# Experts stage: gathered slots in place of scattered rows, the second matrix read in place, and small scan operations on other engines

**Profiler page.** The page is one execution under the profiler, slowest core; times in us unless marked ns, Lnnn a source line. Parts: engine busy times, 40 slices in busy tenths (PEclk is TensorE's granted clock), DMA queues, the critical chain, the costliest instruction groups (busy, mean ns, idle before and its releaser), DMA issues. The chain is left out here.

```text
span 675.6 us, 8497 instructions
## 1 busy us (share of the span) xinstructions
PE 516.0 (76%) x2606; PEld 414.0 (61%) x2606; DVE 419.6 (62%) x1036; ACT 232.8 (34%) x543; POOL 269.4 (40%) x268
## 2 busy tenths in 40 slices
PE   4956619999998999478899999469699761088850
PEld 2633207888886787356788888348598751088850
DVE  4539996898899885785444350669423374067647
ACT  2782501112212132344323542440366340034433
POOL 0005750877876678066141622230011034524433
PEclk9988858999999899689999999779899955579995
DMA  6000010000000000220000000650000100111122
GB/s 241 2 0 0 0 39 1 2 0 1 1 1 0 1 0 1 91 66 0 1 0 0 0 0 0 256 94 1 0 1 1 33 1 20 43 45 55 55 72 89
DMA packets 21700, 20.54 MB, mean 30 GB/s; under 512 B 4512, under 2 KB 18976, under 8 KB 21280
## 3 DMA queue, kind: packets, MB, share of 16 engines
q1 hardware_dynamic: 20384, 17.49, 8.6%
q0 software_dynamic: 1280, 2.63, 1.2%
HBM read 14.85 MB, written 5.26 MB: 30 GB/s over the span
## 5 line engine op out<-in xcount | busy, mean ns | idle before, releaser
L791 PE MATMUL terms_psum<-x_scaled,scores 128*128 128x256 f32 x512 | 117.0, 383 | 1.2 <-DVE terms L885 1.2
L791 PEld LDWEIGHTS terms_psum<-x_scaled,scores 128*128 128x128 f32 x512 | 96.2, 193 | 13.6 <-issue 1.4
L673 POOL TENSOR_TENSOR x_scaled<-x_heads,source_scale 128x512 f32<-128x512 f32 x62 | 67.0, 1112 | 8.3 <-PEq L136 8.3
L255 POOL TENSOR_TENSOR x_res<-x_res,layer_out 128x128 f32<-128x128 f32 x48 | 22.7, 504 | 106.6 <-ACT layer_out L248 106.6
L1038 PE MATMUL hidden_psum<-hidden_high,mlp_weights_high 128*128 128x512 f32 x128 | 51.0, 399 | 6.7 <-ACT gelu_out L1109 2.6
L1038 PE MATMUL hidden_psum<-hidden_low,mlp_weights_high 128*128 128x512 f32 x128 | 49.9, 390 | 0.0
L1038 PE MATMUL hidden_psum<-hidden_high,mlp_weights_low 128*128 128x512 f32 x128 | 49.9, 390 | 0.0
L1845 ACT ACTIVATE expert_hidden<-slot_up_psum,slot_vecs 128x128 f32<-128x128 f32 x96 | 27.4, 368 | 64.5 <-PE slot_up_psum L1808 64.5
L664 POOL TENSOR_TENSOR terms<-terms 128x768 f32<-128x768 f32 x15 | 27.2, 1814 | 51.3 <-DVE terms L858 51.3
L858 DVE TENSOR_TENSOR terms<-terms_psum,target_scale 128x768 f32<-128x768 f32 (+1 forms) x32 | 34.7, 1086 | 20.5 <-PE terms_psum L796 20.5
L673 DVE TENSOR_TENSOR x_scaled<-x_heads,scale_psum 128x512 f32<-128x512 f32 x75 | 46.0, 680 | 0.0
(11 more groups left out here) (285 smaller groups left out, 1205.2 us busy)
## 6 DMA issues: line engine op xcount, KB each, us to landing
expert_w<-in_ew1T SPq DMA_DIRECT2D x1, 2048.0 KB, 7.8
expert_w<-in_ew2T SPq DMA_DIRECT2D x1, 2048.0 KB, 12.2
slots<-clear_slots SPq DMA_DIRECT2D x1, 1548.0 KB, 10.3
slot_rows<-slots SPq DMA_DIRECT2D x24, 64.5 KB, 1.8
x_res<-in_L_attn_x SPq DMA_DIRECT2D x4, 256.0 KB, 4.0
level_mask<-in_level_masks SPq DMA_DIRECT2D x1, 1024.0 KB, 10.2
mlp_late_weights<-in_h1T SPq DMA_DIRECT2D x1, 1024.0 KB, 5.2
mlp_late_weights<-in_h2T SPq DMA_DIRECT2D x1, 1024.0 KB, 8.9
```

Source lines behind the costliest of these rows:

```text
L255: self.nc.gpsimd.tensor_tensor(self.x[:, c, :], self.x[:, c, :], self.ao[:, c, :], ALU.add).then_inc(self.sem("x_added"), 1)
L673: return engine.tensor_tensor(heads(xs[:, k, level, :]), heads(p.xb[:, c, :]), e, ALU.mult)
L791: nc.tensor.matmul(p_terms[:, l, :], gm[:, k, j, r, :], xs[:, k, j, r * DI:(r + 1) * DI], start=(n == 0), stop=(n == len(parts) - 1))
```

**Starting point.**

| | before |
|---|---|
| median of 3 runs | 676.81 us (676.5 to 677.88) |
| profiled execution | 677.49 us, its span 675.6 us |
| mean granted TensorE clock | 0.88 |
| PE busy | 516.0 us (76%) |
| PEld busy | 414.0 us (61%) |
| DVE busy | 419.6 us (62%) |
| ACT busy | 232.8 us (34%) |
| POOL busy | 269.4 us (40%) |
| DMA | 20.54 MB in 21700 packets |

**Computes.**

```
x = x + layernorm(scan(layernorm(x)));  x = x + layernorm(mlp(layernorm(x)))
x = x + layernorm(attention(layernorm(x)));  x = x + layernorm(experts(layernorm(x)))

def experts(x):                                # E, D, F = 8, 128, 512
    assign = argmax(x @ centroids.T, axis=1)   # one expert for each row
    xhat = (x - mean) * rsqrt(var + 1e-5)
    h = relu((xhat * ln_g[e] + ln_b[e]) @ w1[e].T + b1[e])
    y = x + h @ w2[e].T + b2[e]
    alpha = sigmoid(x @ centroids.T)[e]
    return alpha * y + (1 - alpha) * x
```

**Modification.** In the experts stage the rows are written in order to `rows` in HBM (SyncE, two halves; the scale of the payload is applied by ScalarE instead of GpSimd). The place of each row is split into slot and position; one-hot matrices of both (VectorE, float32r) are multiplied by 16 matmuls into a table that holds for every slot and position the number of its row, and, for places without a row, a spare number. Each of now 23 slots is gathered from `rows` by an indirect DMA on GpSimd, six slots ahead of its return; the loads on SyncE, the table `slots` and its clearing are gone. All 23 slots keep a buffer of their own. TensorE reads the second matrix directly from the resident weights at an address that it loads from `owner`; VectorE copies the first matrix only. The loops over slots are unrolled. The affinities stay in one PSUM bank without copies to SBUF, the normalised tile is written once, and the gate's operations come later in VectorE's order. In the scan four small VectorE operations go to ScalarE and two on GpSimd replace one of VectorE.

```diff
+USED = SL - 1
+AHEAD = 6
@@ scan, ScalarE
+                if c == 3:
+                    a.wait_ge(S("scales_in"), 64)
+                    p.link(a, nc.scalar.activation(p.half_s1[:], p.scales[:, 0, :], ACT.Copy, scale=0.5), "act_step")
+                    for m in range(FB):
+                        ins = nc.scalar.activation(p.s12[:, m:m + 1], p.half_s1[:, m:m + 1], ACT.Copy, scale=p.scales[:, 1, m:m + 1])
...
+                if c == HALF_DONE - 1:
+                    p.after(a, "c_squared", NT // 2 - 1)
+                    nc.scalar.activation(ss[:, p.half(0)], ss[:, p.half(0)], ACT.Identity, scale=LN_EPS / DI,
+                                         bias=p.bias[:, 3:4]).then_inc(S("c_eps"), 1)
@@ scan, VectorE
-            p.link(v, nc.vector.tensor_scalar(p.half_s1[:], p.scales[:, 0, :], 0.5, None, ALU.mult), "dve_step")
-            nc.vector.tensor_tensor(p.s12[:], p.half_s1[:], p.scales[:, 1, :], ALU.mult).then_inc(S("silu_scales"), 1)
-            mixer_eps(p, v, 0)
...
-            p.layer_factors(v, 0)
+            p.root_inverse(v, 0, "layer", p.rstd_o)
@@ scan, GpSimd
+                if c == HALF_DONE:
...
+                    p.link(g, nc.gpsimd.tensor_tensor(p.shift_o[:, half], p.mom[:, half, 0], p.rstd_o[:, half], ALU.mult), "pool_step")
+                    nc.gpsimd.tensor_scalar(p.shift_o[:, half], p.shift_o[:, half], -1.0, None, ALU.mult).then_inc(S("layer_stats"), 1)
@@ attention, SyncE and GpSimd
-                p.load(sp, "slots_cleared", p.slots.rearrange("(n p) d -> p n d", p=P), p.clear[:])
...
-                p.link(g, nc.gpsimd.memset(p.clear[:, :, 0:D], 0.0), "pool_step")
...
-                nc.gpsimd.tensor_copy(p.clear[:, :, D], p.route[:, slice(*ROUTE[4])]).then_inc(S("clear_set"), 1)
@@ experts, routing: SyncE
+                for n in range(2):
+                    sp.wait_ge(S("payload_set"), (n + 1) * NT // 2)
+                    p.load(sp, "rows_kept", p.rows.rearrange("(c p) d -> p c d", p=P)[:, p.half(n), :], pay[:, p.half(n), :])
@@ routing: TensorE
-                tile_pairs(t, body)
+                for c in range(NT):
+                    if c < NT - 1:
+                        turn(c + 1)
+                    t.wait_ge(S("f_xt_out"), c + 1)
+                    nc.tensor.matmul(aff[:, c, :], p.xt[:, c % 2, :], cent[:], start=True, stop=True).then_inc(S("f_multiplied"), 1)
...
+                t.wait_ge(S("tile_hot"), 1)
+                for c in range(NT):
+                    if c % 4 == 0:
+                        t.wait_ge(S("row_hot"), c // 4 + 1)
+                    ins = nc.tensor.matmul(pn[:, 0:2 * USED], row_hot[:, c, :], tile_hot[:, c, :, :].rearrange("p a q -> p (a q)"),
+                                           start=(c == 0), stop=(c == NT - 1))
@@ routing: ScalarE
+                for c in range(NT):
+                    a.wait_ge(S("f_normed"), c + 1)
+                    nc.scalar.activation(pay[:, c, :], x4[:, c, :], ACT.Copy, scale=ratio[:, c:c + 1]).then_inc(S("payload_set"), 1)
@@ routing: VectorE
-                    nc.vector.tensor_copy(tile(x4, c), p.xn[:, k, :]).then_inc(S("f_kept"), 1)
...
-                    nc.vector.tensor_copy(tile(aff, c), pa[:, k, 0:E]).then_inc(S("f_aff_out"), 1)
...
-                nc.vector.tensor_scalar(gate[:], top[:], -87.0, None, ALU.max).then_inc(S("aff_bounded"), 1)
...
+                nc.vector.tensor_scalar(gate[:], top[:], -87.0, None, ALU.max).then_inc(S("aff_bounded"), 1)
...
-                nc.vector.tensor_copy(slot[:], slot_f[:]).then_inc(S("slots_ready"), 1)
...
+                step(nc.vector.tensor_tensor(tile_hot[:, :, 1, :], tiles[:, 0:USED].unsqueeze(1).to_broadcast([P, NT, USED]),
+                                             per_row(slot_tile[:], USED), ALU.is_equal))
+                nc.vector.tensor_tensor(tile_hot[:, :, 0, :], tile_hot[:, :, 1, :], per_row(numbers, USED), ALU.mult).then_inc(S("tile_hot"), 1)
+                v.wait_ge(S("iota_out"), 1)
+                for n in range(4):
+                    some = slice(4 * n, 4 * n + 4)
+                    nc.vector.tensor_tensor(row_hot[:, some, :], row_iota[:].unsqueeze(1).to_broadcast([P, 4, P]),
+                                            per_row(slot_f[:, some], P), ALU.is_equal).then_inc(S("row_hot"), 1)
...
+                v.wait_ge(S("slots_numbered"), 1)
+                nc.vector.tensor_copy(take[:], pn[:, 0:USED]).then_inc(S("sources_ready"), 1)
+                step(nc.vector.scalar_tensor_tensor(spare[:], pn[:, USED:2 * USED], -1.0, spare[:], ALU.add, ALU.mult))
+                nc.vector.tensor_tensor(give[:], spare[:], pn[:, 0:USED], ALU.add).then_inc(S("targets_ready"), 1)
@@ routing: GpSimd
-                p.link(g, nc.gpsimd.tensor_tensor(pay[:, :, 0:D], x4[:], per_row(ratio[:], D), ALU.mult), "pool_step")
...
-                for c in range(NT):
-                    g.indirect_dma_start(p.slots, bass.IndirectOffsetOnAxis(ap=slot[:, c:c + 1], axis=0),
-                                         pay[:, c, :], None).then_inc(S("scattered"), 16)
-                g.wait_ge(S("scattered"), 16 * NT)
@@ slots: SyncE
-                    sp.dma_start(xs[:, q, :], p.slots.rearrange("(n p) d -> n p d", p=P)[bass.ds(n, 1), :, :].rearrange("n p d -> p (n d)")).then_inc(S(f"slot_in{q}"), 16)
@@ slots: TensorE
+                def expert(n):
+                    return t.value_load(owner[0:1, n:n + 1], min_val=0, max_val=E - 1)
...
                         ins = nc.tensor.matmul(pd[:, k, 0:D], hid[:, k, m * P:(m + 1) * P],
-                                               weights[:, q, 1, m * D:(m + 1) * D],
+                                               w2[:, bass.ds(FB * e + m, 1), :].rearrange("p a d -> p (a d)"),
                                                start=(m == 0), stop=(m == FB - 1))
@@ slots: VectorE
-                    nc.vector.tensor_copy(weights[:, q, 1, :], w2[:, bass.ds(FB * e, FB), :].rearrange("p m d -> p (m d)"))
...
-                    nc.vector.tensor_copy(tok[k][:], xs[:, q, D:D + 1]).then_inc(S("s_tokens"), 1)
@@ slots: GpSimd
+                g.wait_ge(S("rows_kept"), 32)
+                g.wait_ge(S("sources_ready"), 1)
+                for n in range(AHEAD):
+                    gathered(n)
+                g.wait_ge(S("targets_ready"), 1)
+                for n in range(USED):
                     p.after(g, "s_out", n)
-                    g.indirect_dma_start(p.routed, bass.IndirectOffsetOnAxis(ap=tok[n % 2][:], axis=0),
+                    g.indirect_dma_start(p.routed, bass.IndirectOffsetOnAxis(ap=give[:, n:n + 1], axis=0),
                                          ys[:, n % 2, :], None).then_inc(S(f"returned{n % 2}"), 16)
+                    if n < USED - AHEAD:
+                        gathered(n + AHEAD)
```

More of the change, by code:

```diff
@@ L331, in program @@
         p.route = p.sb(ctx, "route_consts", [P, ROUTE[-1][1]])
-        p.clear = p.sb(ctx, "clear_slots", [P, SL, D + 1])
-        p.slots = nc.dram_tensor("slots", (SL * P, D + 1), F32, kind="Internal").ap()
+        p.rows = nc.dram_tensor("rows", (T, D), F32, kind="Internal").ap()
         p.routed = nc.dram_tensor("routed", (T + SL * P, D), F32, kind="Internal").ap()
@@ L1557, in experts @@
         x4 = p.sb(s, "x4", [P, NT, D])
-        pay = p.sb(s, "payload", [P, NT, D + 1])
+        pay = p.sb(s, "payload", [P, NT, D])
         cent = p.cent
-        aff = p.sb(s, "affinity", [P, NT, E])
         gate = p.sb(s, "gate", [P, NT])
@@ L1569, in experts @@
         ends = p.sb(s, "expert_ends", [P, 6, E])
-        before = p.sb(s, "ends_before", [1, SL, E])
+        before = p.sb(s, "ends_before", [1, USED, E])
         slot_f = p.sb(s, "slot_float", [P, NT])
-        owner_f = p.sb(s, "owner_float", [1, SL])
-        slot = s.enter_context(nc.sbuf_tensor("slot", [P, NT], U32))
-        owner = s.enter_context(nc.sbuf_tensor("owner", [1, SL], I32))
+        slot_tile = p.sb(s, "slot_tile", [P, NT])
+        owner_f = p.sb(s, "owner_float", [1, USED])
+        owner = s.enter_context(nc.sbuf_tensor("owner", [1, USED], I32))
+        row_iota = p.sb(s, "row_numbers", [P, P])
+        row_hot = s.enter_context(nc.sbuf_tensor("row_hot", [P, NT, P], F32R))
+        tile_hot = s.enter_context(nc.sbuf_tensor("tile_hot", [P, NT, 2, USED], F32R))
+        spare = p.sb(s, "spare_numbers", [P, USED])
+        take = s.enter_context(nc.sbuf_tensor("slot_source", [P, USED], U32))
+        give = s.enter_context(nc.sbuf_tensor("slot_target", [P, USED], U32))
         vecs = p.sb(s, "expert_vecs", [P, E, D + 2 + FB])
-        upto, rank, tiles, numbers, _ = (p.route[:, lo:hi] for lo, hi in ROUTE)
+        upto, rank, tiles, numbers, unfilled = (p.route[:, lo:hi] for lo, hi in ROUTE)
         with ExitStack() as b:
             pt = p.ps(b, "e_xt_psum", [P, 2, 512])
-            pa = p.ps(b, "aff_psum", [P, 2, 512])
+            pa = p.ps(b, "aff_psum", [P, 512])
             pp = p.ps(b, "position_psum", [P, 512])
             pc = p.ps(b, "count_psum", [P, 512])
```

(141 more changed lines are left out.)

87 lines of the change are left out of this document (25 added, 62 removed).

**Forecast.** The prediction took GpSimd's indirect DMAs to bound the slot loop, at 2.55 us a slot. It summed 676.8 - 22.5 + 2 - 2.5 to about 653.5 us, said 653, range 645 to 662 us.

**Effect.** The edit saved 4.0% of the run time.

| | before | after |
|---|---|---|
| median | 677.35 us of 4 runs (676.5 to 678.48) | 650.35 us of 4 runs (648.66 to 652.45) |
| profiled execution | 677.49 us, span 675.6 us | 652.45 us, span 649.6 us |

The ratio is 0.9602, with a 95% interval of 0.9569 to 0.9635: 27 us faster.

A forecast was written before the change was run, and what follows sets the result against it.

The forecast's parts named there:

- this mechanism: Experts: the serial scatter before all slots goes; only the first gather precedes the first slot, others hide under earlier slots.
- The serial scatter goes: Experts, before the first slot: first indirect DMA near 566 us, first turn at 569.5 instead of 592.25, 22.5 us earlier.
- Routing nearly unchanged: Routing chain: about 5 us removed (gate operation, affinity and tile copies), about 5 us added (one-hot products, 16 small matmuls).
- GpSimd becomes the limit of the slot loop: Slot loop: one gather and one return cost 2.55 us of GpSimd a slot, more than 2.32 before.
- The loop loses 2 us: Slot loop: seventeen pairs cost 4 us extra, one slot fewer saves 2.3; net zero to 4 us lost, 2 likeliest.
- TensorE's address loads: Slot loop: address work for the second matrix costs up to 0.3 us a slot, hidden in part under GpSimd's pitch.
- 1 to 3 us from the scan and the clearing: Outside the slot loop: cleared slots and small scan operations were expected to gain 1 to 3 us.
- The sum: Whole kernel: 676.8 - 22.5 + 2 - 2.5, given as about 653.5 us and stated as 653.
- The first term: Forecast sum: the 22.5 us by which the first slot's turn was to come earlier.
- the other two: Forecast sum: 2 us lost over the slot loop, and 2.5 us gained elsewhere, from cleared slots and small scan operations.
- The other side: Slot loop: clock stays at half, a slot takes 4.6 us, kernel ends near 700 us; chance of slower 0.03.

**Why the prediction was right.**

The main cause of the measured outcome is the overlap of the indirect DMAs with the slots' work. Before, GpSimd scattered 16 tiles in front of all slots, and TensorE turned the first slot 25.05 us after the first of these DMAs; now it does so 2.95 us after the first gather, 22.1 of the 26.0 us between the spans of the two profiled executions. With all 23 gathers put in front of the first slot again and every other part of the change kept, the kernel took 676.55 us (one run) against 650.35 and 677.35 before.

The prediction had this mechanism and gave 653 us in a range of 645 to 662. Step by step:

- *The serial scatter goes: the first DMA starts near 566 us instead of 567.20, and the first slot is turned 3.5 us after it instead of 25.05, together 22.5 us earlier (22.75 by its own times).* The mechanism is right and the size nearly: from first DMA to first turn 22.1 us are gone. The first DMA starts at 564.10 us, for reasons that stand in the next points.
- *Routing nearly unchanged, 5 us removed and 5 us added.* Both sides too small, and the sum 1.2 us longer. The normalise and affinity part became 4.2 us shorter and the chain behind it 2.0 us, since the gate operation left it: its 2.02 us had ended together with a multiplication of GpSimd, and now it takes 0.17. The one-hot products added 6.4 us. A piece was not foreseen: the first gather, which stands in the next block of the program, starts 2.17 us after its table is cast, where the scatter in the same block needed 1.10 us. None of these pieces was tried by itself.
- *GpSimd becomes the limit of the slot loop at 2.55 us a slot.* Right: 2.61 us. With the gathers replaced by plain loads on another engine the returns came every 2.12 us and the kernel took 644.81 us.
- *The loop loses 2 us.* Mis-sized, and with the other sign: it gained 0.8 us. The 17 pairs cost 17 x (2.608 - 2.323) = 4.8 us, and one slot fewer counts 2.3, as foreseen. The term that was missing is the end: the last five returns, with no gathers between them, came every 1.79 us and gave 2.7 us. The first slot came through 0.6 us sooner, too. With the second matrix copied by VectorE again the last five took 11.7 us instead of 8.9, 2.33 us each as before the change, and the kernel 652.97 us. That 1.79 us is still less than the 2.12 us with plain loads is put down to a lead that the other engines gained while GpSimd was the limit; this was not tried.
- *TensorE's address loads cost up to 0.3 us a slot.* No run shows a cost: with them in place and no gathers the returns came every 2.12 us, less than the 2.32 before.
- *1 to 3 us from the scan and the clearing, 2.5 in the sum.* Too small: the experts began 4.3 us earlier. In the scan it was not the few operations' own work but their wait for GpSimd, 1.80, 1.25 and 1.57 us for 4 or 8 elements a row, which pushed two tiles from 10.1 to 12.9 and 13.0 us; put back alone they lengthened these tiles by 5.05 us and the kernel to 655.84 us. The clearing's memset delayed the attention's scores by 2.4 us when put back alone. Together that is over 7 us, of which 3 were given back: the MLP lost 1.6 us, beside a granted clock of 0.83 over 300 to 310 us where it had been full, and the attention's second half took 50.2 us instead of 48.7, beside a clock of 0.74 over 470 to 490 us instead of 0.91. Both losses are gone with the scan part put back, and the second also with the memset back, each time with the clock of before; what lowers the clock there stays open. How much of the scan's 5 us survives to the end stays open between 2.6 us (profiled executions) and 5.5 us (medians).
- *The sum.* 676.8 - 22.5 + 2 - 2.5 is 653.8, not 653.5. In its terms the traces gave 22.1 - 1.2 = 20.9, then 0.8 gained instead of 2 lost, and 4.3 instead of 2.5: 26.0 us where 23.0 were foreseen. The first term was 1.6 us too large, the other two 2.8 and 1.8 us too small. That they cancel in part is luck; the range doesn't hang on it, since the first term carries the result.
- *The other side, a clock that stays at half through the slot loop (700 us).* It did not happen: the clock from 567 to 629 us was 0.97.

**What to carry to other kernels.**

An indirect DMA of 128 rows took GpSimd 1.25 to 1.30 us from start to next start here, as a gather or as a scatter. So turn a scatter that all must wait for into gathers that each consumer waits for alone, and count the DMAs of the loop first: here two a slot made GpSimd the new limit, and work taken off other engines showed only after the last gather. Look at the longest durations of the smallest VectorE operations: one that takes ten times what its like take elsewhere, and ends when an operation of GpSimd ends, should be moved to ScalarE or to a moment when GpSimd is idle. Follow early gains to the end of the kernel before booking them; two fifths of what the steps before the experts gained was given back.

**What the runs showed of the hardware.**

- Some VectorE operations on 128x4 or 128x8 elements waited to the end of the operation that GpSimd had under way: 1.79, 1.25 and 1.57 us, each ending within 0.05 us of GpSimd's, against 0.16 us for one that fell between two. A tensor_scalar on 128x16 took 2.02 us the same way, while a reduction just before it (0.29 us) ran beside the same operation of GpSimd; a reciprocal on 128x8 took 0.18 us inside an operation of 1.81 us. In the changed kernel eight bn_aggr operations ran beside an operation of GpSimd in 0.64 us, and the addition behind them waited (timeline of both engines):

```profile
207.47 1.81 POOL L666 TENSOR_TENSOR terms<-terms 128x768 f32<-128x768 f32 x1 [2.02 <-DVE terms L870]
207.69 0.64 DVE L187 BATCH_NORM_AGGREGATE layer_moments<-layer_row_stats 128x2 f32<-128x6 f32 x8
208.37 0.93 DVE L190 TENSOR_TENSOR layer_moments<-layer_moments,layer_eps 128x8 f32<-128x8 f32 x1
```

  The Trainium skill, page "SBUF — State Buffer", section "Who interferes with whom", states this as a port pair that the two engines share and lock for a whole instruction, taken on VectorE's side by tensor_scalar in its fast mode and, against operations of GpSimd that read SBUF, by operations with two SBUF inputs. The traces agree, though they don't name the mode: the three tensor_scalar (1.79, 1.25 and 2.02 us) and the two operations with two SBUF inputs (1.57 and 0.93 us) waited, the reciprocal, the reduction and bn_aggr didn't.
- Indirect DMAs of 128 rows: gathers back to back had a pitch of 1.25 us ((570.56 - 565.56)/4), gathers and returns in turn 1.30 us. Both kept GpSimd busy for almost the same time, 995 ns (gathers) and 993 ns (returns).
- The granted clock of a later stretch changed with small shifts of work before it: 0.74 or 0.91 over the same 20 us (470 to 490), in kernels that differ by one memset of 2.66 us on GpSimd. It is the same in each of the seven traces: 0.74 in four, 0.91 in the three kernels with the memset or the old scan.
